# A gated-attention and FFN layer: one wait of the projection dropped, one weight tile quantised earlier, the last tile ended on two engines

**Trace summary.** How to read it: one execution, slowest core, us unless ns; L and a number is a source line. 1 busy time by engine, 2 the same in 40 slices (tenths; PEclk the granted TensorE clock), 3 DMA queues, 4 the chain that set the end, 5 groups by cost and what they waited for, 6 DMA issues and landing times.

```text
span 954.2 us, 13466 instructions; the slowest of 8 cores (950.8 to 954.2 us)
## 1 busy us (share of the span) xinstructions
PE 913.7 (96%) x4790; PEld 419.5 (44%) x4790; DVE 499.7 (52%) x852; ACT 358.4 (38%) x496; POOL 103.6 (11%) x129
## 2 busy tenths in 40 slices
PE   2989999999999999899998999999999999999996
PEld 1445445445445444444433444444444444444442
DVE  7787666706616348888884677314124333112212
ACT  3767644434334314676752323012113332311011
POOL 4210000000000001444440000001000000000000
PEclk9999999999999999999999999999999999999998
DMA  9934667678935592757789889603116443000111
GB/s 203 211 101 137 195 159 196 209 156 183 261 87 172 51 186 68 148 100 133 150 232 221 264 280 275 212 1 133 55 46 166 144 143 111 1 34 34 67 67 45
DMA packets 53634, 134.40 MB, mean 141 GB/s; under 512 B 21568, under 2 KB 22208, under 8 KB 52032
## 3 DMA queue, kind: packets, MB, share of 16 engines
q1 hardware_dynamic: 43104, 97.14, 35.8%
q0 software_dynamic: 10176, 36.26, 18.4%
q10 hardware_dynamic: 288, 0.14, 0.1%
HBM read 136.23 MB, written 12.58 MB: 156 GB/s over the span
## 4 chain that ended last, share of the span: by engine, by line
PE 73%; DVE 15%; DMA 6%; issue 3%; ACT 1%; DVEq 0%; SPq 0%; ACTq 0%; POOLq 0%
PE PP L889 22%; PE PP L849 19%; PE PP L621 10%; PE PP L639 10%; DVE ST L1223 4%; DVE ST L1225 3%; DMA STG<-wfc 3%; PE PP L652 3%; PE PP L671 2%; DMA STG<-x 1%; PE PP L900 1%; DVE STG L1416 1%; DMA WOL<-wo 1%; PE PP L678 1%; DVE ZT L1483 1%
## 5 line engine op out<-in xcount | busy, mean ns | idle before, releaser
L849 PE MATMUL PP<-Y,WB 128*128 128x512 bf16 x1024 | 228.6, 381 | 6.5 <-DVE WB L1420 5.5
L889 PE MATMUL PP<-WPJ,H 128*128 128x512 bf16 x840 | 185.4, 379 | 0.0
L849 PEld LDWEIGHTS PP<-Y,WB 128*128 128x128 bf16 x1024 | 98.0, 98 | 129.0 <-issue 16.9
L1158 ACT ACTIVATE H<-PP,COLS,QS 128x1024 bf16<-128x1024 f32 x64 | 73.6, 1200 | 145.8 <-PE PP L866 145.8
L889 PEld LDWEIGHTS PP<-WPJ,H 128*128 128x128 bf16 x840 | 82.0, 98 | 99.6 <-issue 1.3
L1416 DVE TENSOR_SCALAR STG<-STG,QS 128x1024 f32<-128x1024 f32 x96 | 75.7, 789 | 88.2 <-PE PP L849 57.3
L1223 DVE BATCH_NORM_STATS2 ST<-PP 128x6 f32<-128x512 f32 x31 | 21.5, 693 | 150.0 <-PE PP L911 141.2
L1387 DVE TENSOR_TENSOR U<-PP,U 128x512 bf16<-128x512 f32 x64 | 42.8, 691 | 98.9 <-PE PP L678 82.7
L1370 DVE TENSOR_REDUCE MXP<-STG 128x1 f32<-128x1024 f32 x64 | 75.5, 1211 | 8.4 <-DMA STG<-wfc 4.4
L1025 ACT ACTIVATE U<-PP,COLS 128x512 bf16<-128x512 f32 x64 | 43.8, 685 | 56.2 <-PE PP L639 55.8
L1013 ACT ACTIVATE V<-PP 128x512 bf16<-128x512 f32 x64 | 37.4, 595 | 68.0 <-PE PP L621 68.0
(11 more groups left out here) (164 smaller groups left out, 1050.5 us busy)
## 6 DMA issues: line engine op xcount, KB each, us to landing
STG<-wfc SPq DMA_DIRECT2D x96, 512.0 KB, 5.0
STG<-wpj SPq DMA_DIRECT2D x64, 512.0 KB, 5.8
STG<-x SPq DMA_DIRECT2D x16, 512.0 KB, 8.8
out<-OUT POOLq DMA_DIRECT2D x15, 512.0 KB, 3.3
XB<-x POOLq DMA_DIRECT2D x16, 256.0 KB, 5.8
scr_x<-XB POOLq DMA_DIRECT2D x16, 256.0 KB, 3.3
X2T<-scr_x POOLq DMA_DIRECT2D x16, 256.0 KB, 4.4
WA<-wv POOLq DMA_DIRECT2D x2, 1024.0 KB, 13.3
```

The costliest lines, as they stand in the source:

```text
L849: m = pe.matmul(ps[:, nh * 512:(nh + 1) * 512], WF[:, (o1 % 4) * 1024 + c * 128: (o1 % 4) * 1024 + (c + 1) * 128], y_at(h, c, nh * 512, 51 ...
L889: pe.matmul(ps[:, nh * 512:(nh + 1) * 512], H[:, f * 1024 + i * 128: f * 1024 + (i + 1) * 128], wpj_at(f)[:, nh * 512:(nh + 1) * 512], sta ...
L1158: a.activation(out=H[:, o1 * 1024:(o1 + 1) * 1024], in_=ps[:, :], func=AF.Gelu, bias=BFCC[:, o1:o1 + 1], scale=QS[:, 3:4]).then_inc(hev_s, 1)
```

**Old kernel.**

| what | value |
|---|---|
| median of 3 runs | 955.55 us |
| the profiled execution: its time | 955.75 us |
| the profiled execution: its span on the slowest core | 954.2 us |
| TensorE matmul (PE) busy | 913.7 us, 96% |
| VectorE (DVE) busy | 499.7 us, 52% |
| ScalarE (ACT) busy | 358.4 us, 38% |
| GpSimd (POOL) busy | 103.6 us, 11% |
| chain that ended last | PE 73%, DVE 15%, DMA 6%, issue 3%, ACT 1% |

**Reference program.**

```python
x = x + ln(attn(ln(x)))          # 2048 x 1024 for each core
x = x + ln(ffn(ln(x)))

def attn(x):                      # QK 256, H 2048, groups of 64 rows
    qk, v = silu(x @ Wqk.T), silu(x @ Wv.T)
    qq, lq, qkk, lk = (rope(qk * gamma[i] + beta[i]) for i in range(4))
    a = relu(qq @ qkk.T / 64 + bias) ** 2          # inside a group
    out = silu(x @ Wg.T) * (a @ v + lq @ (lk.T @ v / n))
    return ln(ln_w, ln_b, out @ Wo.T + bo)

def ffn(x):                       # 1024 -> 4096 -> 1024, LoRA of rank 16
    h = gelu(x @ fq(W_fc).T + b_fc + 2 * (x @ A_fc.T) @ B_fc.T)
    return h @ fq(W_proj).T + b_proj + 2 * (h @ A_proj.T) @ B_proj.T
# fq: w -> round(w / s) * s with s = max|w| / 127 over the whole matrix
```

**Modification.** Projection tile 5 is no longer held until all 64 gated pieces are done; tiles 4, 8 and 12 keep their own waits. `NP0` goes from 4 to 3, and W_fc tile 4 (the fifth) is quantised after norm step 15, ahead of norm step 16, where W_proj tile 3 stood. On ScalarE the LoRA copy moves from behind the coefficients of norm step 15 to ahead of them. The wait for the norm's weights moves from before norm step 0 into norm step 1. The second half of the last tile is scaled, added to the residual and shifted on VectorE alone, while ScalarE does the first half; the second half is stored first.

```diff
-NP0 = 4
+NP0 = 3
@@ SyncE, the last stores
-            for nh in range(2):
+            for nh in (1, 0):
...
-                sp.wait_ge(out_s, NT + nh)
+                sp.wait_ge(out_s, NT + 1 - nh)
@@ TensorE
-            pe.wait_ge(gt_s, 64)
             for t in range(5, NT):
                 wo_tile(t)
@@ ScalarE, ln_step
+                if i == NT - 1:
+                    a.wait_ge(qs_s, 1)
+                    lora1_out(0)
                 if i < LN_ACT:
                     a.wait_ge(lnv_s, i + 1)
...
-                if i == NT - 1:
-                    a.wait_ge(qs_s, 1)
-                    lora1_out(0)
@@ ScalarE, final_out
-                for lo, n in ((0, 1024),) if t < NT - 1 else \
-                        ((0, 512), (512, 512)):
...
+                n = 1024 if t < NT - 1 else 512
+                at_o = (t % 2) * 1024
+                a.activation(out=OUT[:, at_o:at_o + n], in_=ps[:, 0:n],
+                             func=ident, bias=LB[:, o:o + 1],
+                             scale=LA[:, o:o + 1]).then_inc(ofin_s, 1)
@@ VectorE, new
+            def last_half(ps):
...
+                v.wait_ge(lns_s, LN_ACT + t + 1)
+                v.scalar_tensor_tensor(
+                    out=OUT[:, at_o:at_o + 512], in0=ps[:, 512:1024],
+                    scalar=LA[:, o:o + 1], in1=X2T[:, at_o:at_o + 512],
+                    op0=OP.mult, op1=OP.add).then_inc(dv, k_dv.up())
+                v.wait_ge(dv, k_dv.n)
+                v.wait_ge(lbl_s, 1)
+                v.tensor_scalar(
+                    out=OUT[:, at_o:at_o + 512], in0=OUT[:, at_o:at_o + 512],
+                    scalar1=LB[:, o:o + 1], scalar2=0.0, op0=OP.add,
+                    op1=OP.add).then_inc(out_s, 1)
@@ VectorE, the order
-            v.wait_ge(ln2_s, 32)
             ln_step(0)
...
             for i in range(8, NT + 1):
                 ln_step(i)
-                if i in (9, 11, 13, 15):
+                if i in (9, 11, 13):
                     quant_pj((i - 9) // 2)
+                elif i == 15:
+                    quant_fc(4)
             n_pj = NP0
             for o1 in range(4, NF):
-                quant_fc(o1)
+                if o1 > 4:
+                    quant_fc(o1)
...
                 final(t, PP[(t - 8 + 2) % 3])
+                if t == NT - 1:
+                    last_half(PP[(t - 8 + 2) % 3])
                 final_add(t)
```

More of the change, by code:

```diff
@@ L338, in build_nc @@
     ofin_s = sm("ffn_ln_out")
+    lbl_s = sm("last_bias")
     dv = sm("dve_step")
@@ L1180, in final_out @@
                 a.wait_ge(lns_s, LN_ACT + t + 1)
[L1181 to L1184, removed]
+                if t < NT - 1:
+                    a.activation(out=LB[:, o:o + 1], in_=NM[:, o:o + 1],
+                                 func=ident, scale=LA[:, o:o + 1]
+                                 ).then_inc(ab_s, k_ab.up())
+                    a.wait_ge(ab_s, k_ab.n)
+                else:
+                    a.activation(out=LB[:, o:o + 1], in_=NM[:, o:o + 1],
+                                 func=ident, scale=LA[:, o:o + 1]
+                                 ).then_inc(lbl_s, 1)
+                    a.wait_ge(lbl_s, 1)
                 if t >= 2:
                     a.wait_ge(ot_s[t % 2], 16 * (t // 2))
-                for lo, n in ((0, 1024),) if t < NT - 1 else \
-                        ((0, 512), (512, 512)):
[L1189 to L1193, removed]
+                n = 1024 if t < NT - 1 else 512
[3 more added lines that the diff above has]
+                             scale=LA[:, o:o + 1]).then_inc(ofin_s, 1)
             for i in range(NT):
@@ L1482, in ln_step @@
                     v.wait_ge(zev_s, u + 1)
+                    if i == 1:
+                        v.wait_ge(ln2_s, 32)
                     v.tensor_mul(out=z[:, :], in0=z[:, :], in1=LN2W[:, :]
@@ L1523, in final @@
                              ).then_inc(lnv_s, 1)
+            def last_half(ps):
+                t = NT - 1
+                o = (t % 2) * 4
+                at_o = (t % 2) * 1024 + 512
+                v.wait_ge(x2l_s[t % 2], 16 * (t // 2 + 1))
+                v.wait_ge(ot_s[t % 2], 16 * (t // 2))
+                v.wait_ge(lns_s, LN_ACT + t + 1)
[9 more added lines that the diff above has]
+                    op1=OP.add).then_inc(out_s, 1)
             def final_add(t):
                 v.wait_ge(x2l_s[t % 2], 16 * (t // 2 + 1))
[L1527 to L1535, removed]
+                n = 1024 if t < NT - 1 else 512
+                at_o = (t % 2) * 1024
+                v.wait_ge(ofin_s, t + 1)
+                v.tensor_add(out=OUT[:, at_o:at_o + n],
+                             in0=OUT[:, at_o:at_o + n],
+                             in1=X2T[:, at_o:at_o + n]).then_inc(out_s, 1)
             angles()
```

**Effect.** New time over old: 0.9956, so close to no change.

The changed kernel took 952.02 us, the median of 20 runs, against 957.12 us for the kernel before in as many. The ratio is 0.9956 with a 95% interval of 0.9946 to 0.9966, so it is faster by 0.3 to 0.5%. The ratio leaves out the slow executions, one of the 20 here (1086.18 us) and four of the 20 before, and so is not the quotient of the two medians. The time was predicted at 952.3 us.

What follows compares the result with a forecast made beforehand. TensorE is busy 96% of the span, so only waits and the tail can be won, with the chain of waits running through VectorE. 0.68 + 1.94 = 2.6 us, plus 0.65 us in the tail, gives 3.3 us: 952.3 us, range 949.0 to 954.6.

Steps and rivals of the forecast that it cites:

- The gating wait: At projection tile 5, TensorE's 3.3 us wait for the last gating goes, but little lasts: VectorE waited only 0.68 us.
- the sum: Whole kernel: 0.68 + 1.94 = 2.6 us from earlier resumption at the longer weight wait, plus 0.65 us in the tail: 3.3 us.
- The fifth FFN tile: Quantised before the next norm step, it ends the shorter weight wait; VectorE reaches following tiles one quantisation, 1.94 us, earlier.
- The longer weight wait: VectorE's 7.49 us wait for a staged weight moves with VectorE, does not vanish; TensorE resumes there about 2.6 us earlier.
- The tail: At the kernel's end, two half adds take 1.29 us; ending one half apart takes off half, 0.65 us.
- The copy on ScalarE: At the last normalised tile, the LoRA copy moved ahead gives back some of TensorE's longer wait; no size given.
- The way to slower: Earlier order of loads and transposes lands the staged load later: one norm step's delay, 3.9 us, would give 956.2 us.

**Why the prediction was right.**

The main cause: the change frees each core of two waits of TensorE of 2.1 us or more and, on most cores, of the stretch at 1.2 GHz behind each. With the quicker tail that shortens a core by 8.7 us where no weight is late. Only about half shows in the time, because on some of the eight cores one FFN weight tile lands up to 16.4 us after its issue, and TensorE now waits up to 4.9 us for it. With the two LoRA weight loads that go out beside its load held back, the changed kernel took 946.44 us (ratio 0.9916) and the kernel before, with the same edit, 954.84 us (0.9991): 8.4 us between them by the medians and 7.2 us by the ratios, against 5.1 and 4.2 us as the kernels stand. The forecast of 952.3 us, with 949.0 to 954.6 us as its range, met the 952.02 us, but partly by errors that cancelled and partly by luck: the fall was forecast at 3.3 us from 955.55 us, and the kernel before took 957.12 us in the rounds of the result.

- **The gating wait.** Projection tile 5 no longer waits for the last gated piece. The prediction saw that 3.3 us wait go and held that little of it would last, since VectorE had been waiting only 0.68 us for TensorE there. This step failed. The 0.68 us was that of one core; on another VectorE waited 2.37 us there, and after the change its norm step began 2.5 us earlier counted from the first projection product. TensorE came to the first LoRA product, behind the projection, 2.3 to 4.8 us earlier, 3.95 us on four cores. With the wait alone put back, the time lost 2.5 us by the ratios, and a core 1.2 to 2.8 us: part does come back at the last normalised tile, as the prediction said, but not most of it.
- **The lower clock.** It was no term of the sum. The page before showed the granted clock at 9 tenths in every slice but the last, and a stretch of 3.4 us does not show in slices of 24 us. In the rows it does: 16 products took 5.30 us behind the wait and 3.62 us without it, 1.7 us on a core for each wait behind which the clock fell.
- **The fifth FFN tile.** The prediction counted one quantisation, 1.94 us. On a core without a late load it is the wait itself, 2.1 us, and on most cores the lower clock behind it as well: with the tile late again, 126.05 us passed between the two LoRA products, which stand ahead of and behind the first half's FFN tiles, on five cores and 124.4 us on a sixth, instead of 122.2. In the time it was worth nothing measurable: with the tile alone put back the ratio was 0.9960 against 0.9956. With the LoRA loads held back it was worth 3.7 us, 950.16 against 946.44 us (3.1 us by the ratios).
- **The longer weight wait.** The prediction took the 3.4 us wait for a quantised weight, which the profiled core had, for one of the whole kernel, and said that it moves with VectorE and does not vanish. It was the wait of single cores: before, two of eight had it, after, three, with 1.5 to 4.9 us. But that it does not vanish from the slowest core was right, and this holds the time up: in the profiled execution the slowest core took 953.2 us against 945.2 us for the median core, and without the late load no core took more than 945.9 us. The 8.0 us between median and slowest core are the most of 19 executions, whose median is 3.5 us; part of such a gap is also that some cores begin the projection up to 5 us after others.
- **The tail.** The last tile's two halves are now ended on two engines. The gain was predicted at 0.65 us, half of the two adds; it measured 0.95 us on every core, from 5.64 to 4.69 us between the last product and the stores' issue. ScalarE's second half pass is off the path as well.
- **The copy on ScalarE.** The prediction named the LoRA copy's earlier place as what gives time back at the last normalised tile. Put back alone, the copy made TensorE's wait for that tile 1.71 us instead of 0.95 us, so the mechanism holds with 0.8 us; the time, 951.79 us with a ratio of 0.9968, is not told apart from the changed kernel's.
- **The way to slower.** The prediction's way to a longer time, a staged load that lands later than before, did not come about; after the change the load took 8.5 to 16.4 us and before 10.1 to 16.4 us. What changed is that TensorE is at the spot earlier.

Why the two loads and the transpose slow each other is open. The Trainium skill, DMA: Bandwidth & Descriptors, section Issuing engines are not separate DMA queues, says that transfers started by SyncE, ScalarE and GpSimd run on the same 16 engines and interleave. The runs agree so far: GpSimd's two loads made SyncE's load take up to 16.4 us, and with them held back it took 5.8 to 9.6 us. But on the slowest core the engines moved 67 GB/s at a full share, so that it is more than two transfers sharing a rate. Whether the loads alone or only the loads beside a transpose do this was not tried, nor why five of the eight cores moved 256 GB/s or more with the same loads in place. The loads were held back on all cores at once, so that a core's own loads are not told apart from those of the others.

**What to carry to other kernels.**

Where the metric is the slowest of several cores, read the waits of all of them: the slowest core's page showed a wait that most cores lacked, and a gain of 8.7 us on a core shortened the time by 5.1 us at most (the medians; 4.2 us by the ratio). One profiled execution may also be untypical of the rest, as here with 8.0 us between its median and its slowest core where the median execution has 3.5. A wait in front of TensorE may cost more than its length, so compare the products behind it with the same products elsewhere. When a change brings the bounding engine forward, look at which loads were late but hidden before: moving two small, not yet needed loads by 50 us was worth nothing measurable to the old kernel (ratio 0.9991, interval up to 1.0002) and 0.4% to the new one (0.9916 against 0.9956).
